# Windowed attention scores: one matmul per head (64 rows, 32 columns) in place of one per pair of heads on zero-padded queries

### Which function is being tuned?

```python
DIM, DEPTH, HEADS, DIM_HEAD, WINDOW = 128, 6, 16, 64, 32
for i in range(DEPTH):
    x = attn_layer(shift_tokens(x), Wqkv[i], q_scale[i], k_scale[i], Wo[i]) + x
    x = ffn_layer(shift_tokens(x), ln_g[i], ln_b[i], W1[i], b1[i], W2[i], b2[i]) + x
...
# attn_layer: q, k, v from x @ Wqkv, q and k l2-normed, scaled and rotated, then
bq = q.reshape(b, h, nw, w, d)                 # w = 32 queries of a window
bk2, bv2 = (look(bk), look(bv))                # 64 keys: the window before and its own
sim = jnp.einsum('bhwie,bhwje->bhwij', bq, bk2) * QK_SCALE
sim = jnp.where(mask, -jnp.finfo(sim.dtype).max, sim)
attn = jax.nn.softmax(sim, -1)
out = jnp.einsum('bhwij,bhwje->bhwie', attn, bv2)
```

### Which lines change?

The queries are kept plain, in one copy over all 128 partitions, and the room of the one padded buffer makes two buffers (`QT`), used by alternate tiles. A score matmul takes the 64 rows of one head and 32 query columns; there are twice as many of them, and each writes 32 partitions of the output. The memset of GpSimd and its semaphore go.

```diff
-        QTz = [sb("QTz%d" % i, 2 * 1024) for i in range(1)]
+        both = sb("both", 2 * 1024)
+        QT = [both[:, 0:1024], both[:, 1024:2048]]
...
-                    Qz = half_of(QTz, e, h).rearrange("p (a w m) -> p a w m", a=PR // 2, w=4)
+                    Q3 = half_of(QT, e, h).rearrange("p (a m) -> p a m", a=PR // 2)
...
                     for p in range(PR // 2):
                         for w in range(2 * b[0], 4):
                             o = n * p + NK * (w // 2 - b[0])
-                            last = mm(sc[h][64 * (w % 2):64 * (w % 2) + 64, o:o + 64],
-                                      Qz[:, p, w, :], K3[:, p, W * w:W * w + NK], start=False,
-                                      stop=(p == PR // 2 - 1 and w >= 2))
+                            for k, part in enumerate((slice(0, DH), slice(DH, P))):
+                                q0 = 64 * (w % 2) + W * k
+                                last = mm(sc[h][q0:q0 + W, o:o + NK], Q3[part, p, W * w:W * w + W],
+                                          K3[part, p, W * w:W * w + NK], start=False,
+                                          stop=(p == PR // 2 - 1 and w >= 2))
                     last.then_inc(S["t_sc%d" % h], 1)
...
                 for h in range(2):
-                    need(act, "t_sc%d" % h, e - len(QTz))
-                    to = half_of(QTz, e, h).rearrange("p (a b c d) -> p a b c d", a=PR // 2, b=4, c=2)
-                    by_channel = trq[0].rearrange("p (a h b d) -> p a h b d", a=PR // 2, h=2, b=2)[:, :, h]
-                    for k, part in enumerate(HALVES):
-                        last = A(to[part, :, 2:, k, :], by_channel[part], ACT.Copy)
+                    need(act, "t_sc%d" % h, e - len(QT))
+                    to = half_of(QT, e, h).rearrange("p (a m) -> p a m", a=PR // 2)
+                    by_channel = trq[0].rearrange("p (a h m) -> p a h m", a=PR // 2, h=2)[:, :, h]
+                    last = A(to[:, :, 64:], by_channel, ACT.Copy)
...
-                    need(act, "t_sc%d" % h, e - len(QTz))
-                    Qz = half_of(QTz, e, h).rearrange("p (a b c d) -> p a b c d", a=PR // 2, b=4, c=2)
-                    q4 = trq[h].rearrange("p (a w q) -> p a w q", a=PR // 2, w=4)
-                    for r in range(2):
-                        last = A(Qz[DH * r:DH * r + DH, :, :, r, :], q4[DH * r:DH * r + DH], ACT.Copy)
-                    last.then_inc(S["a_QT%d" % h], 1)
+                    need(act, "t_sc%d" % h, e - len(QT))
+                    A(half_of(QT, e, h), trq[h], ACT.Copy).then_inc(S["a_QT%d" % h], 1)
...
-            act.wait_ge(g_qz, 1)
...
-            for q_ in QTz:
-                last = G.memset(q_[:, :], 0.0)
-            last.then_inc(g_qz, 1)
```

More of the change, by code:

```diff
@@ L197, in program @@
         diag, wmod_s, wq_s, wk_s, wv_s = buf(P), buf(768), buf(P), buf(P), buf(P)
-        stages = [arena[:, 0:2048], arena[:, 2048:4096], wqk[:, 2048:], KT[:, 0:2048], KT[:, 2048:4096], QTz[0][:, :]]
+        stages = [arena[:, 0:2048], arena[:, 2048:4096], wqk[:, 2048:], KT[:, 0:2048], KT[:, 2048:4096], both[:, :]]
         wv_st, wo_st = [a[:, 0:1024] for a in stages], [a[:, 1024:2048] for a in stages]
@@ L293, in program @@
                                                  sem("t_x2T"), sem("a_xa"))
-        g_init, g_qz, v_edge, v_maskh = sem("g_init"), sem("g_qz"), sem("v_edge"), sem("v_maskh")
+        g_init, v_edge, v_maskh = sem("g_init"), sem("v_edge"), sem("v_maskh")
         t_fin, a_fin = sem("t_fin"), sem("a_fin")
```

### What did one profiled run look like?

How to read it: one execution, slowest core, us unless ns; L and a number is a source line. 1 busy time by engine, 2 the same in 40 slices (tenths; PEclk the granted TensorE clock), 3 DMA queues, 4 the chain that set the end, 5 groups by cost and what they waited for, 6 DMA issues and landing times.

```text
span 480.4 us, 10895 instructions; the slowest of 8 cores (474.9 to 480.4 us)
## 1 busy us (share of the span) xinstructions
PE 439.9 (92%) x3594; PEld 322.0 (67%) x3594; DVE 363.2 (76%) x947; ACT 334.6 (70%) x620; POOL 220.5 (46%) x218
## 2 busy tenths in 40 slices
PE   3798999977889999798999999999999999999977
PEld 3364557945557777665867867767776776777766
DVE  5826567677678886878988989888887898789734
ACT  1435767555558787575788788778878878877864
POOL 0000002005386584467567567548656657565700
PEclk9998999999789999799999999999999999999999
DMA  6896430000000200010200021002200100000000
GB/s 174 242 272 201 147 134 1 1 1 0 1 0 14 88 3 2 10 39 10 89 1 3 30 47 70 2 1 56 89 2 2 45 1 3 1 1 2 2 1 18
DMA packets 22003, 21.71 MB, mean 45 GB/s; under 512 B 7230, under 2 KB 19132, under 8 KB 21052
## 3 DMA queue, kind: packets, MB, share of 16 engines
q1 hardware_dynamic: 21516, 20.55, 14.3%
q10 hardware_dynamic: 432, 0.46, 0.4%
HBM read 20.80 MB, written 0.20 MB: 44 GB/s over the span
## 4 chain that ended last, share of the span: by engine, by line
PE 48%; issue 16%; DVE 11%; POOL 9%; SPq 5%; ACT 5%; DMA 4%; DVEq 0%; POOLq 0%; ACTq 0%
PE ps L599 10%; PE ps L441 8%; PE ps L531 6%; PE ps L760 5%; PE ps L702 4%; PE ps L738 4%; POOL arena L1938 3%; DMA arena<-const_own_mask 3%; POOL arena L1951 2%; PE ps L517 2%; PE ps L788 2%; POOL arena L1959 2%; SPq L380 2%; PE ps L556 2%; PE ps L549 2%
## 5 line engine op out<-in xcount | busy, mean ns | idle before, releaser
L441 PE MATMUL ps<-ident,arena 128*128 128x128 f32 x479 | 79.4, 289 | 20.6 <-DMA ident<-const_eye 5.8
L441 PEld LDWEIGHTS ps<-ident,arena 128*128 128x128 f32 x479 | 55.9, 145 | 42.8 <-issue 12.5
L599 PE MATMUL ps<-wqk,xa 128*128 128x512 f32 (+1 forms) x156 | 78.9, 634 | 1.2 <-ACT xa L1098 1.2
L760 PE MATMUL ps<-arena,wvo 128*128 128x128 f32 (+1 forms) x608 | 74.4, 276 | 1.3 <-ACT arena L1177 1.3
L760 PEld LDWEIGHTS ps<-arena,wvo 128*128 128x128 f32 x608 | 71.3, 192 | 3.0 <-ACT arena L1177 2.6
L1951 POOL TENSOR_TENSOR arena<-arena,small 128x512 f32<-128x512 f32 x34 | 35.5, 1044 | 76.5 <-DVE small L1606 76.5
L1944 POOL TENSOR_TENSOR arena<-arena 128x512 f32<-128x512 f32 x40 | 50.8, 1271 | 33.8 <-DVE arena L1574 33.8
L1968 POOL TENSOR_TENSOR arena<-arena,small 128x512 f32<-128x512 f32 (+1 forms) x38 | 36.3, 956 | 41.8 <-DVE small L1648 41.2
L1938 POOL TENSOR_TENSOR arena<-arena 128x512 f32<-128x512 f32 x34 | 43.2, 1272 | 5.5 <-DVE arena L1564 5.0
L1959 POOL TENSOR_TENSOR arena<-arena,small 128x512 f32<-128x512 f32 x40 | 41.8, 1044 | 6.0 <-DVE small L1606 5.0
L702 PEld LDWEIGHTS ps<-KT,QTz 128*64 128x64 f32 x1088 | 35.0, 138 | 8.3 <-issue 7.3
(11 more groups left out here) (144 smaller groups left out, 873.1 us busy)
## 6 DMA issues: line engine op xcount, KB each, us to landing
wqk<-in_L_ffn_Wqkv SPq DMA_DIRECT2D x6, 1024.0 KB, 5.8
w1b<-in_L_ffn_W SPq DMA_DIRECT2D x6, 341.0 KB, 3.2
arena<-const_own_mask SPq DMA_DIRECT2D x1, 1216.0 KB, 13.2
arena<-in_L_attn_x SPq DMA_DIRECT2D x4, 256.0 KB, 7.3
KT<-values_by_channel SPq DMA_DIRECT2D x2, 512.0 KB, 9.8
KT<-in_L_ffn_Wo SPq DMA_DIRECT2D x2, 512.0 KB, 11.3
arena<-values_by_channel SPq DMA_DIRECT2D x2, 512.0 KB, 10.6
arena<-in_L_ffn_Wo SPq DMA_DIRECT2D x2, 512.0 KB, 12.0
```

The costliest lines, as they stand in the source:

```text
L441: return nc.tensor.transpose(o, i, ident[0:n, 0:n])
L599: return mm(o, tokens_in(e, 0)[:, c:], wqk[:, w:w + 512], start=True, stop=True)
L760: last = mm(op[:, c:].rearrange("p (w q) -> p w q", q=W), wvo[:, o:o + P], of_head(j), start=(h == FIRST_OUT and j == 0), stop=(h != FIRST ...
```

### How long did it take before?

| what | before |
|---|---|
| median of 3 runs | 480.37 us (479.44 to 480.5) |
| the profiled execution's own time | 482.16 us |
| span of its slowest core (core 4) | 480.4 us |
| spans of the 8 cores | 474.9 to 480.4 us |
| PE matmul busy | 439.9 us, 92% |
| PE weight loads busy (overlap PE) | 322.0 us, 67% |
| VectorE (DVE) busy | 363.2 us, 76% |
| ScalarE (ACT) busy | 334.6 us, 70% |
| GpSimd (POOL) busy | 220.5 us, 46% |
| mean granted TensorE clock, core 4 | 0.979 |

### Did it help?

New time over old: 0.990, so faster.

The changed kernel takes 476.05 us (median of 13 runs) beside 481.74 us for the kernel before (13 runs taken with it). The ratio is 0.990, 95% interval 0.9875 to 0.9925: faster by 1%, where 5.5% slower was forecast. The profiled execution has spans of 469.6 to 476.6 us, mean 473.2, where the 8 cores had 474.9 to 480.4 before, mean 477.4.

The account below looks back on a forecast made before the run. The prediction took PE to set the pace in the layers. Added score matmuls cost +30.6 us (27 plus 3.6), less 3 to 5 us for slack and earlier queries, giving 507 us, between 495 and 514; chance of slower 0.87.

Parts of the forecast that it names:

- PE time that is added goes almost whole into the end: In the layers: PE is busy 18.06 of a stage's 18.20 us, so added PE time lengthens the kernel almost fully.
- twice as many score matmuls cost twice the time, +30.6 us: Score blocks: 30 whole halves at 0.9 us each (27 us) plus 8 packed halves at 0.45 (3.6 us).
- one record's stream, 55 to 58 ns, for each matmul however narrow: Score matmuls on PE: only neighbours' records overlap, so 32 narrow ones cost about 1.8 us where 16 cost 0.92.
- ACT's time mostly does not count: In the layers: ACT is busy 15.09 us with 3 us of slack per stage, so time removed there mostly gains nothing.
- 17.5 us of ACT for the whole tiles' copies: Query copies on ACT: 60 of 589 ns, 35.3 us in all; half as many removes some 17.5 us.
- 3 to 5 us off its sum for slack at the ends and for earlier queries: Deducted from the added +30.6 us: 3 to 5 us for slack at first and last tiles and earlier queries.
- The faster outcome that the prediction priced: Score block stays at 1.15 us with four array parts at once, shorter ACT copies shorten waits: 477 us; chance faster 0.09.

### Why was the prediction wrong?

**The main cause of what was measured.** The kernel is 1% faster because ACT copies a half's queries by one instruction of 128 partitions (596 ns) in place of two of 64 (589 ns each), and the packed tiles' queries likewise. With all these copies put back to two each, and the rest of the change left in, the kernel measured 0.9987 of the time before (0.995 to 1.0024), where the whole change gives 0.990. The cleanest measure is the time from the 12th of a core's 38 mask matmuls to the last, "the later layers", in which every core has a granted clock of 1.00: there the change gained 4.9 us (225.4 to 220.5), and putting the copies back lost 4.0 of them. In whole tiles two things stood behind the copy of half 0, the first of a tile's two halves: the keys' copy on ACT, which the scores need, and on PE four transposes of probabilities that write the PSUM bank the queries are read from. With two copies in half 0 alone, from the keys' transposes to the mask matmul of the scores it was 1.92 us, and with one 1.60; these copies alone are 2.7 of the 4.9 us. The packed tiles' copies, which stand in the same place, are the other 1.3. The remaining 0.8 to 0.9 us come from the narrow matmuls, whose block is 0.05 us shorter.

**Right: PE time that is added goes almost whole into the end.** When the same narrow matmuls were sent in an order that made each block 2.08 us longer, the parts of a stage became 2.05 and 2.08 us longer, the later layers 42.9 us for 43.9 us of added blocks, and the kernel took 546.54 us, ratio 1.128.

**Wrong: twice as many score matmuls cost twice the time, +30.6 us.** This step missed, and it set the sign: I forecast 1.8 us for the 32 narrow matmuls of a half where 16 wide ones cost 0.92. I had read blocks of 16 wide score matmuls and of 4 value matmuls, which each took half the full price, and took for the reason that the two records of a float32 matmul follow each other on their part of the array, that starts stay in order, and that so only neighbours' records overlap: one record's stream, 55 to 58 ns, for each matmul however narrow. The rows fitted another reading as well: each part has its own stream, and the two parts in use work side by side. Then 64 records on four parts are 16 streams of 56 ns, 0.90 us and a drain, and that is what came: 1.03 us from the block's start to the next group's, where 32 records on two parts took 1.08. The order of starts shows it directly. In the changed kernel four records have begun by 251.60, and all four began within 20 ns:

```profile
251.52 0.26 PE L705 MATMUL ps<-KT,both 64*32 64x64 f32 x4
```

By the starts in the trace the wide ones came in twos, 7 ns apart, each two 58 ns after the last, and the narrow ones in fours, each four 56 ns after the last, but for a longer first step (106 and 80 ns). A reading that was made on two parts alone could not tell "half price by overlap of neighbours" from "half price by two parts", and they differ only at four. The Trainium skill says in "TensorEngine Tiling (Array Packing)", Key Properties, that different tiles can load weights and multiply in parallel; this trace agrees, with four parts in the time of two.

**Wrong: ACT's time mostly does not count.** I argued from the stage's totals: PE busy 18.06 of 18.20 us, ACT 15.09, so what leaves ACT would only be slack. The prediction counted 17.5 us of ACT for the whole tiles' copies and left out the packed tiles', another 3.4. Of these 21 us or so, 4.0 us came back in the later layers, about a fifth; "mostly not" holds as an amount, but it is nearly the whole result. The prediction took 3 to 5 us off its sum for slack at the ends and for earlier queries: that is near the 4.0 in size, but no wait was worked out for it, so the size is luck, and it was subtracted from a cost that was not there. The fault was to read PE's 99% as "PE waits for nothing". A record of PE lasts 0.22 us from its start though the next may start 0.06 us later, so by my estimate a wait of up to about 0.15 us hides behind the last record's end. Starts show it: with two copies of half 0 the probabilities' transposes began 0.85 us after the six feed-forward matmuls ahead of them, with one copy 0.67 us, and PE shows 0.14 us of idle time with two and 0.13 with one from half 1's mask matmul to half 0's, though that part of the stage is 0.31 us longer with two. Also it matters which of ACT's copies gets shorter. With the same 9 us of extra ACT work in half 1's copies the later layers stayed at 220.5 us (ratio of the time 0.9912), in half 0's they took 223.2 (0.9952).

**Rivals that fell.** The second query buffer: with one buffer the ratio was 0.9888, the later layers 220.5 us as with two. The narrow matmuls as the main gain: with the old wide ones on plain queries the ratio was 0.9875 and the later layers took 221.3 us, so 4.1 of the 4.9 us are there without them. The memset that went lay at the side: before the first scores the kernels took 117.6 and 117.3 us. The faster outcome that the prediction priced, the four parts of the array at once and shorter copies, 477 us, is the one that came, 476.05; it had been given a chance of 0.09.

### What carries over to other kernels?

A copy out of PSUM of 512 columns cost the same for 64 partitions as for 128 (589 and 596 ns), and so did one of 256 columns (377 and 382 ns), so a layout that splits it by partition doubles it; look what stands behind that copy, on its engine and on its bank, since only a copy with something waiting behind it gives time back. Splitting the score matmuls over four parts of the array in place of two cost nothing (1.03 us a block beside 1.08) with neighbours in the stream on different parts, and 2.08 us a block with them sorted by part: interleave them, and measure starts, not busy time. When a picture of overlap was read from two parts, write down what a rival picture says for four before the sum is made.

### What did the runs show of the hardware that was not expected?

- Four matmuls of 64 rows and 32 columns on four parts of the array start 6 to 7 ns apart, and 64 float32 records (each with its own weight load) pass in 1.03 us, 16 ns a record. The Trainium skill, "TensorEngine Tiling (Array Packing)", Instruction Overhead, gives about 60 cycles for each matmul, by our estimate 25 ns at 2.4 GHz. On this trace that can hold for one part (56 ns a record) and not for the engine (16 ns): the measurement decides.
- The order decides: the same 64 records sorted by part take 3.11 us, and the kernel 1.128 of the time before in place of 0.990. Around each change of part only about eight records, in 0.20 us, came closer than 56 ns. The Trainium skill speaks in "TensorE: Matmul & The Clock Gate", The mechanism, of a 64-deep reorder window by which PE pulls weight loads ahead of matmuls in flight; in this trace no more overlap than those eight records shows, and a block of 64 records in a bad order was not mended by it.
- Matmuls of two row groups wrote to the same PSUM bank at the same time, on different partitions of it (the four that start within 20 ns are two of each), with no loss that shows: 1.03 us a block against 1.08 us for the wide ones.
